# Keeping one more prepared weight chunk in DRAM between the two halves of a squeeze-expand gate

**Profile.** One profiled execution on the slowest core, in us unless ns is written; L12 is line 12 of the kernel. 1 busy time (PEld: TensorE's weight loads), 2 busy tenths in 40 slices (PEclk: granted clock), 3 DMA queues, 4 the chain that ended last, 5 costly groups with the idle time before them and its releaser, 6 DMA issues.

```text
span 741.6 us, 15540 instructions
## 1 busy us (share of the span) xinstructions
PE 701.4 (95%) x6212; PEld 691.2 (93%) x6212; DVE 507.8 (68%) x728; ACT 425.3 (57%) x628; POOL 417.2 (56%) x322
## 2 busy tenths in 40 slices
PE   1989799999999999999998999999999999999992
PEld 1979799999999999999998999999999999999992
DVE  2559958576556788887866774555557878787872
ACT  1545446546677766666675555444476666666562
POOL 1758578787799435161407787888886626161100
PEclk9999999999999999999999999999999999999996
DMA  9899928979958599898899899778693579898487
GB/s 317 242 276 339 318 85 274 311 282 368 357 181 314 186 329 351 289 350 294 291 399 373 279 346 391 285 257 337 220 373 122 171 241 350 289 346 303 167 333 300
DMA packets 132117, 215.72 MB, mean 291 GB/s; under 512 B 4496, under 2 KB 112592, under 8 KB 112592
## 3 DMA queue, kind: packets, MB, share of 16 engines
q1 hardware_dynamic: 120864, 134.95, 55.7%
q10 hardware_dynamic: 11184, 79.80, 26.8%
HBM read 135.04 MB, written 79.69 MB: 290 GB/s over the span
## 4 chain that ended last, share of the span: by engine, by line
PE 83%; DVE 7%; DMA 4%; issue 2%; SPq 1%; ACT 1%; POOL 1%; ACTq 0%
PE bank L422 30%; PE bank L408 26%; PE bank L360 13%; PE bank L375 11%; PE bank L385 4%; DVE raw L685 2%; DMA raw<-L_rec_W 2%; DVE h L676 2%; DMA slot<-r_x 2%; DVE t2p L791 1%; SPq L250 0%; SPq L217 0%; ACT spread L548 0%; POOL packed L324 0%; ACT h L542 0%
## 5 line engine op out<-in xcount | busy, mean ns | idle before, releaser
L408 PE MATMUL bank<-turned,wt 128*128 128x128 f32 x2048 | 273.9, 277 | 4.0 <-DVE h L676 2.7
L408 PEld LDWEIGHTS bank<-turned,wt 128*128 128x128 f32 x2048 | 251.4, 193 | 5.8 <-issue 2.9
L422 PE MATMUL bank<-wt,h 128*128 128x128 f32 x2048 | 246.0, 275 | 0.0
L324 POOL COPY packed<-slot 128x512 f32<-128x512 f32 x171 | 202.6, 1191 | 72.9 <-PE bank L360 49.9
L422 PEld LDWEIGHTS bank<-wt,h 128*128 128x128 f32 x2048 | 236.9, 192 | 1.4
L510 ACT ACTIVATE turned<-bank 128x512 f32<-128x512 f32 x256 | 152.1, 595 | 108.3 <-PE bank L360 108.2
L676 DVE TENSOR_TENSOR h<-bank,h 128x512 f32<-128x512 f32 x192 | 131.8, 690 | 108.3 <-PE bank L408 108.3
L520 ACT ACTIVATE wt<-bank 128x512 f32<-128x512 f32 x208 | 124.0, 597 | 134.8 <-PE bank L375 128.3
L723 DVE TENSOR_TENSOR slot<-bank,spread 128x512 f32<-128x512 f32 x224 | 154.6, 691 | 51.8 <-PE bank L422 49.4
L548 ACT ACTIVATE slot<-slot 128x1024 f32<-128x1024 f32 x112 | 115.0, 1051 | 44.3 <-DVE slot L723 44.2
L324 POOL COPY packed_third<-slot 128x512 f32<-128x512 f32 x85 | 104.1, 1225 | 55.2 <-issue 28.8
(11 more groups left out here) (54 smaller groups left out, 195.0 us busy)
## 6 DMA issues: line engine op xcount, KB each, us to landing
slot<-r_x SPq DMA_DIRECT2D x64, 1024.0 KB, 9.3
out<-slot ACTq DMA_DIRECT2D x56, 1024.0 KB, 7.8
raw<-L_rec_W SPq DMA_DIRECT2D x88, 512.0 KB, 7.5
kept_w<-wt ACTq DMA_DIRECT2D x12, 1024.0 KB, 6.8
wt<-kept_w SPq DMA_DIRECT2D x12, 1024.0 KB, 4.9
out<-spread ACTq DMA_DIRECT2D x8, 1024.0 KB, 8.8
turned<-L_rec_W SPq DMA_DIRECT2D x8, 512.0 KB, 8.0
packed<-L_rec_W SPq DMA_DIRECT2D x8, 512.0 KB, 7.8
```

The source lines that it names most:

```text
L324: nc.gpsimd.tensor_copy(packed_of(half, j, t, g)[:, :, :], x_tile(half, t)[:, :, g * GC:(g + 1) * GC].rearrange("p d c -> p c d")).then_in ...
L408: mm = nc.tensor.matmul(mm_bank[g % MM_BANKS][:, c * P:(c + 1) * P], wt_c[:, g * GC + c, :], turned[g % 2][:, c, :], start=True, stop=True)
L422: mm = nc.tensor.matmul(mm_bank[g % MM_BANKS][:, c * P:(c + 1) * P], h[:, g * GC + c, t * P:(t + 1) * P], wt_c[:, g * GC + c, :], start=Tr ...
```

**Starting point.**

- time, median of 3 runs (lowest to highest): 739.12 us (738.67 to 740.59)
- profiled execution: time, span: 743.37 us, 741.6 us
- TensorE matmul / weight load, busy: 701.4 us (95%) / 691.2 us (93%)
- VectorE / ScalarE / GpSimd, busy: 507.8 us (68%) / 425.3 us (57%) / 417.2 us (56%)
- DMA: 215.72 MB, mean 291 GB/s

**Computes.**

```python
# x (512, 512, 64), W1 (64, 128, 512), W2 (64, 512, 128)
h = einsum('bdc,cid->bci', x, W1) + b1
h = relu((h - m1) * (g1 * rsqrt(v1 + 1e-5)) + be1)
y = einsum('bci,cdi->bcd', h, W2) + b2
y = (y - m2) * (g2 * rsqrt(v2 + 1e-5)) + be2
return sigmoid(transpose(y, (0, 2, 1)))          # (512, 512, 64)
```

**Modification.** The second chunk of W1, (phase 0, chunk 1), joins the list of kept chunks: the first half stores it after preparing it, and the second half loads it in place of W1's rows and no longer scales, transposes and copies it. In the first half, the last four lots of chunks 1 to 3 of W1 get homes of their own in the upper half of `spread`, so that each of the eight lots of a chunk has one. The functions that read `KEPT` and the homes are not changed otherwise.

```diff
-    KEPT = [(0, 2), (0, 3), (1, 0)]
+    KEPT = [(0, 1), (0, 2), (0, 3), (1, 0)]
+    FAR = 4
...
+        half_spread = P * C // 2
+        raw += [spread[:, half_spread + s * LOT * BANK:half_spread + (s + 1) * LOT * BANK].rearrange(
+            "p (c n) -> p c n", n=P) for s in range(FAR)]
+        assert FAR * LOT * BANK <= half_spread and RAW + FAR == LOTS
...
-        raw_loaded = [sem(f"raw_loaded{s}") for s in range(RAW + MORE)]
+        raw_loaded = [sem(f"raw_loaded{s}") for s in range(RAW + MORE + FAR)]
...
         def lot_home(half, phase, j, q):
 
-            return (LOTS * (j - 1) + q) % (RAW + MORE) if phase == 1 and j > 0 else q % RAW
+            if phase == 1 and j > 0:
+                return (LOTS * (j - 1) + q) % (RAW + MORE)
+            if half == 0 and phase == 0 and j > 0 and q >= RAW:
+                return RAW + MORE + q - RAW
+            return q % RAW
...
-                if home >= RAW and (j - 1) * LOTS + q < RAW + MORE:
+                if RAW <= home < RAW + MORE and (j - 1) * LOTS + q < RAW + MORE:
```

**Estimate beforehand.** The prediction took TensorE to bound the kernel where the change acts. From 739.1 us it subtracted 9.9 us saved and added 2.5 us for the second half's transfers, giving 731.7 us, range 728.5 to 736.5 us.

**Outcome.** Run time went down by 0.69%.

The kernel after takes 735.42 us (median of 6 runs, 732.5 to 737.0), the kernel before 740.29 us beside it (6 runs, 738.67 to 742.66): the ratio is 0.9931, with a 95% interval from 0.9904 to 0.9957. The second measurement, with 12 runs, gave 735.44 us beside 739.82 us, 0.994 (0.9916 to 0.9963). About 4.4 to 4.9 us are gained.

The account below looks back on a forecast made before the run.

Parts of the forecast that it names:

- The saving, 9.9 us: Second half, first chunk, second tile: without W1's preparation, 16 groups take 21.3 us instead of 31.2 us, saving 9.9 us.
- the boundary: Between that stretch's first two matmuls 4.71 us pass because VectorE scales a lot first; 2.9 us of the saving.
- What the late x tile costs, 2.5 us: Second half, about 417 to 458 us: 16 MB must pass, second x tile behind last kept piece; 2.5 us charged.
- The store in the first half, nothing: The added 4 MB store beside the first half's second chunk was counted as costing nothing.
- The far homes, nothing: The four far homes lift waits of the load queue only; TensorE gains nothing from them.
- The strongest way to the other side: X tile behind the kept piece and first-half store each hold TensorE some 6 us; time 741 us.

**Why the prediction was right, and where its sum was off.**

The main cause of the measured gain is the one that the prediction named: with W1's second chunk loaded from DRAM, TensorE no longer transposes it in the second half, which takes 7.27 us out of the first chunk's second tile in the trace; a tile of x that then lands late gives 5.07 us of it back there. With the kept chunk alone, without the four far homes, the kernel took 737.22 us, 0.9945 of before; with the far homes alone 739.6 us, 0.9984. The forecast of 731.7 us with a range from 728.5 to 736.5 held the time, 735.42 us, but its two terms were both off, and both made the forecast too fast. With the sizes that the trace shows the sum would be 739.1 - 7.27 + 5.07 = 736.9 us, just above the range; the runs were faster than that for a reason that stays open (below), so it is in part luck that the range held.

**The saving, 9.9 us.** The prediction took the stretch from the matmul at 419.30 us to the one that opens the next chunk at 450.51 us, 31.2 us, for 16 groups, and read the 4.71 us between the first two matmuls in the chain of waits (419.30 and 424.01 us) as a stop at the boundary. In the trace after, the same stretch takes 23.94 us, so the saving was 7.27 us. The chain had gone over to VectorE there, and its two rows of matmul are three groups apart, not one: TensorE's own rows have two more in between, which start at 420.47 and 421.80 us. TensorE worked on, as this window of the kernel before shows (4.94 of 5.00 us busy):

```profile
419.00:424.00 5.00, 4.94 (x45) 4.75 (x44) 3.92 (x5) 2.51 (x5) 3.94 (x3) 1.00 0.80 287
```

So the stretch had 18 groups. The removed work is 16 times 0.44 us, some 7.0 us, and of the 2.9 us for a boundary less than 0.3 us existed.

**What the late x tile costs, 2.5 us.** The mechanism was forecast: 16 MB had to pass in a stage that became shorter, and the second x tile, behind the last kept piece, would be late. The size was short: 5.07 us in the trace. The sum counted with engines that are busy all the time, but from 420 to 430 us the DMA share was only 0.72 and 0.54 in two stretches of 5 us, since the kept pieces and the stores had not been issued yet; about 3.7 us of transfer time (5 us times 0.28 and 0.46, an estimate) were left unused and were missing at the end. And no term stood for the clock: after the wait of 3.2 us the granted clock was 0.57 for 4 us, which cost another 1.8 us or so (1.64 us in two groups and 0.2 us in the transpose ahead of them).

That this is the cause was shown from three sides. With the 4 MB store of that stage made 32 times smaller (most of that tile is then missing in the output) TensorE never waited, and the time was 0.9894 of before. With the x tile issued ahead of the last kept piece, the piece landed 21.2 us after its issue, TensorE waited 5.0 us for it, and the time was 0.999. With the same stores issued eight groups earlier, in the stretch in which the engines had been idle, the wait was gone, and the kernel took 731.76 us, 0.9899, beside 735.44 us for the change as it stands: 8.06 us under the 739.82 us of before, about what the removed work is worth. The Trainium skill, page "DMA: Bandwidth & Descriptors", section "Issuing engines are not separate DMA queues", says that transfers started by different engines run on the same 16 DMA engines and interleave; the traces agree: GpSimd could pack the late tile, a load of the SyncE queue, at 455.71 us in place of 460.63 once the stores of the ScalarE queue were issued earlier.

**The store in the first half, nothing.** Right: from 90 to 140 us TensorE was busy 49.94 of 50.00 us in the profiled execution after, with a DMA share of 0.85 (0.62 before). From the matmul with which TensorE goes on near 88 us to a scaling of weights in the third chunk it took 67.65 us in the trace after and 67.64 us in that of the far homes alone, a kernel without that store.

**The far homes, nothing.** Near enough: 0.9984 of before, with an interval from 0.9969 to 1.0, so between 0 and 2.3 us. Whether they give a microsecond or two stays open.

**The strongest way to the other side,** a stall of some 6 us in the second half and another one in the first, came half true: the stall in the second half was there with 5 us, the one in the first half was not.

One thing stays open. By the stage alone the traces give 7.27 - 5.07 = 2.2 us, the runs 4.4 to 4.9 us, and the interval of the repeat begins at 2.7 us. The rest of the kernel hides no further saving in the traces: from the scaling in the third chunk (155.64 us after, 159.79 before) to the end, the two traces of the change are 2.4 and 2.5 us shorter than the one before, and the one with the early store is 7.5 us shorter, near the 8.06 us of its runs. Both profiled executions of the change, 737.0 and 738.85 us, were slower than the median. Over the 12 runs of the repeat the time goes with the mean granted clock: the four at 0.993 took 731.8 to 734.0 us, the four at 0.989 took 736.9 to 740.5. So the stall may be shorter in executions that were not traced. That is not shown: in the first half, near 88 us, a wait of 2.7 us is followed by a stretch at the lower clock in some traces and not in others, and the mean clock does not tell the two places apart.

**What to carry to other kernels.**

Before the length of a stretch is divided by a number of groups, count the groups in the trace of the engine itself: a chain of waits that passes to another engine hides work that goes on, and the busy time in a window tells whether there was a stop. A stage that gets shorter keeps its bytes: add up what has to pass in its new length, at the rate of a stretch with a DMA share of 1.00, and look for idle stretches of the DMA engines ahead of the jam, as transfers that could be issued there may cost nothing (here a store whose data had been ready earlier cost TensorE no wait). Changing the order at the saturated place only chose what was late here.

**What the runs showed of the hardware.**

A wait of 3.0 to 3.2 us in which TensorE had no work was followed by a stretch at the lower clock in each of the three traces that had it (the granted clock was 0.57 from 462 to 466 us in the first), so that 3.2 us of waiting cost 5.1 us. A wait of 5.0 us was followed by one too (0.50 from 460 to 464 us). After a wait of 2.7 us near 88 us five of the eight traces have such a stretch and three do not (1.00 throughout); of the two traces of the kernel after, one has it and one does not. The Trainium skill, page "TensorE: Matmul & The Clock Gate", section "Part 1: The HAM clock gate", tells of such a gate, which halves the clock of an idle engine from 2.4 to 1.2 GHz; the traces agree, as four transposes took 0.85 us behind the wait and 0.44 us otherwise.

The DMA engines of this one core moved 422 GB/s for 20 us at a share of 1.01, loads and stores mixed. The Trainium skill, page "DMA: Bandwidth & Descriptors", section "Where 436 GB/s comes from", gives 435 GB/s as the ceiling of the ports, and the row of 422 GB/s comes close to it.

The part of the program that both kernels share differs from run to run, before the change can act: the first lot of W1's second chunk landed at 52.55 us in the trace before and at 50.48 us in the trace after, though the first load into a far home was issued only at 52.07 us.
